# First edge pass of a graph network: vector work for two groups of 512 edges at a time, and eight message buffers

**Profiler page.** How to read it: one execution, slowest core, us unless ns; L and a number is a source line. 1 busy time by engine, 2 the same in 40 slices (tenths; PEclk the granted TensorE clock), 3 DMA queues, 4 the chain that set the end, 5 groups by cost and what they waited for, 6 DMA issues and landing times.

```text
span 2448.9 us, 60923 instructions
## 1 busy us (share of the span) xinstructions
PE 2017.1 (82%) x19505; PEld 1769.4 (72%) x19505; DVE 1617.7 (66%) x4221; ACT 958.7 (39%) x1452; POOL 1496.3 (61%) x1470
## 2 busy tenths in 40 slices
PE   4677777777777777788885999869999978999993
PEld 2466666666666666667764999859999877999983
DVE  8798899899999998899995678632222251222227
ACT  1377777777777778655553011120000021000000
POOL 0077666666666667777775001177777767777762
PEclk9788899898889889987787999979999988999995
DMA  8334444444444445333233777536666633666651
GB/s 262 119 117 150 137 143 147 143 141 140 146 146 141 142 145 164 98 86 87 84 85 116 270 274 271 199 102 221 223 216 217 210 131 107 223 221 216 218 162 54
DMA packets 184616, 396.15 MB, mean 162 GB/s; under 512 B 75367, under 2 KB 105669, under 8 KB 178239
## 3 DMA queue, kind: packets, MB, share of 16 engines
q1 hardware_dynamic: 139455, 300.74, 37.1%
q0 software_dynamic: 45056, 94.07, 11.9%
HBM read 257.42 MB, written 137.20 MB: 161 GB/s over the span
## 4 chain that ended last, share of the span: by engine, by line
PE 57%; DVE 15%; issue 11%; ACT 10%; POOL 4%; DMA 2%; DVEq 1%; ACTq 0%; POOLq 0%; SPq 0%
PE ps L1803 20%; PE ps L1883 7%; PE ps L1650 6%; PE ps L1787 5%; PE ps L1742 4%; PE ps L1680 3%; ACT middle L870 3%; PE ps L1628 2%; ACT root L890 2%; ACT middle L868 2%; PE ps L1656 2%; POOL ring L757 2%; DVE aggT L1141 1%; DVE aggT L1295 1%; DVE early L1315 1%
## 5 line engine op out<-in xcount | busy, mean ns | idle before, releaser
L721 POOL DMA_INDIRECT m_dram<-early,add_idx x832 | 872.5, 1049 | 454.6 <-issue 433.5
L1803 PE MATMUL ps<-middle,early 128*128 128x256 bf16 x4998 | 572.1, 274 | 0.0
L1803 PEld LDWEIGHTS ps<-middle,early 128*128 128x128 bf16 x4998 | 493.3, 101 | 55.6
L1372 DVE TENSOR_TENSOR aggT<-ps,aggT 128x32 f32 x576 | 110.6, 192 | 468.5 <-PE ps L1787 408.0
L1650 PE MATMUL ps<-early,wf 21*128 21x128 f32 x1664 | 273.4, 310 | 114.4 <-DVE middle L1242 48.0
L1650 PEld LDWEIGHTS ps<-early,wf 21*128 21x128 f32 x1664 | 231.5, 211 | 171.2 <-issue 133.0
L757 POOL DMA_INDIRECT ring<-h_dram,idx_stage x288 | 272.5, 946 | 87.6 <-issue 84.4
L757 POOL DMA_INDIRECT ring<-x_dram,idx_stage x288 | 272.3, 946 | 87.6 <-issue 83.0
L1680 PE MATMUL ps<-wf,middle 128*128 128x128 f32 x1664 | 280.7, 323 | 0.0
L1656 PE MATMUL ps<-ring,early 32*128 32x128 f32 x1664 | 276.6, 312 | 0.0
L1680 PEld LDWEIGHTS ps<-wf,middle 128*128 128x128 f32 x1664 | 250.2, 230 | 15.8 <-issue 5.2
(11 more groups left out here) (230 smaller groups left out, 3590.1 us busy)
## 6 DMA issues: line engine op xcount, KB each, us to landing
middle<-a_dram SPq DMA_DIRECT2D x102, 768.0 KB
a_dram<-root SPq DMA_DIRECT2D x119, 448.0 KB
root<-m_dram SPq DMA_DIRECT2D x33, 1254.0 KB, 5.8
middle<-a_dram SPq DMA_DIRECT2D x34, 832.0 KB
aggT<-m_dram SPq DMA_DIRECT2D x16, 1254.0 KB, 6.4
ring<-h_dram SPq DMA_DIRECT2D x832, 16.0 KB
m_dram<-early,add_idx POOLq DMA_INDIRECT x832
early<-in_edge_weight SPq DMA_DIRECT2D x103, 128.0 KB
```

The lines of the kernel that those rows point to most:

```text
L721: nc.gpsimd.indirect_dma_start(out=m_dram[:, :], out_offset=bass.IndirectOffsetOnAxis(ap=add_idx[:, v, j:j + 1], axis=0), in_=msg[:, v % 4 ...
L1803: ins = nc.tensor.matmul(ps[:, 1 - u // 4, 0:SPAN], xs[:, k, w, :], a_ring[:, w, :], start=w == 0 and k == 0, stop=w == NW - 1 and k == 2)
```

**Timings so far.**

| | before |
| --- | --- |
| time, median of 3 runs | 2450.0 us (2449.08 to 2454.08) |
| profiled execution: its time, its span | 2450.63 us, 2448.9 us |
| busy in the span: TensorE, VectorE, ScalarE, GpSimd | 82%, 66%, 39%, 61% |
| scatter of messages (L721), GpSimd | 832 DMAs, 872.5 us, 1049 ns each |

**Computes.**

```python
# ssp(v) = softplus(v) - log 2
h = x @ W_in + b_in
Wij = (ssp(f_ij @ Wf1 + bf1) @ Wf2 + bf2) * edge_weight[:, None]
agg = segment_sum(h[idx_j] * Wij, idx_i)            # idx_i = src, idx_j = dst
x = layernorm(x + ssp(agg @ Wo1 + bo1) @ Wo2 + bo2)
# twice, relu after each:
mean = segment_sum(x[src], dst) / max(count, 1)
y = relu(mean @ Wl.T + bl + x @ Wr.T)
x = layernorm(x + y)
```

**Modification.** Pairs of quads.

In the first pass, VectorE now writes these once for two quads, with twice the elements: in odd steps the near one-hot (`spread`) and the window one-hots (`win_hot`), in even steps the row numbers (`add_idx`) and the slot numbers, pairs, values and slot one-hots (`rank_pair`). The product and the sum over windows that give the rank of an edge stay one for each quad, but the sum now stands behind the window one-hots and the slot tables of the step. The message tile has eight buffers where it had four, and the source column is copied into it for four quads at once. The near rows have a place of their own, since the second half of the messages lies where they were. Semaphore counts follow.

```diff
-        spread = early[:, 0:1024].rearrange("p (b e) -> p b e", b=2)
+        spread_pairs = [early[:, a:a + 1024] for a in (0, 1664)]
...
-        msg = early[:, 8448:8448 + 16 * MF].rearrange("p (b j f) -> p b j f", b=4, j=4)
...
+        msg = [v.rearrange("p (b j f) -> p b j f", b=4, j=4) for v in (early[:, 8448:8448 + 16 * MF], middle[:, 4096:4096 + 16 * MF])]
...
+        last_rows = sb("last_rows", [P, 4, F])
+        near_rows = [middle[:, 6400 + 512 * b:6912 + 512 * b].rearrange("p (j f) -> p j f", f=F) for b in range(3)] + [last_rows[:, :, :]]
...
-        def scattered(eng, k, v, ago):
-
-            eng.wait_ge(added[0][v % 4], 64 * (2 * k + v // 4 + 1 - ago))
+        def near_spread(v):
+
+            a = 512 * (v % 2)
+            return spread_pairs[v // 2 % 2][AT_NEAR, a:a + 512]
+
+        def pairs_of(k, v):
+
+            return k * (U // 2) + v // 2 + 1
+
+        def scattered(eng, k, v):
+
+            eng.wait_ge(added[v // 4][v % 4], 64 * k)
...
-            def scatter(v, q):
-                pool.wait_ge(s["add_idx_ready"], q + 1)
+            def scatter(i, v, q):
+                pool.wait_ge(s["add_idx_ready"], pairs_of(i, v))
                 pool.wait_ge(s["x_ready"], q + 1)
                 pool.sem_inc(s["adds_begun"], 1)
                 for j in range(4):
                     nc.gpsimd.indirect_dma_start(
                         out=m_dram[:, :], out_offset=bass.IndirectOffsetOnAxis(ap=add_idx[:, v, j:j + 1], axis=0),
-                        in_=msg[:, v % 4, j, :], in_offset=None,
-                    ).then_inc(added[0][v % 4], 16)
+                        in_=msg[v // 4][:, v % 4, j, :], in_offset=None,
+                    ).then_inc(added[v // 4][v % 4], 16)
...
-                    nc.scalar.copy(rows[:, v % 4], windows(ps[:, 4, :])).then_inc(s["rows_sb"], 1)
+                    nc.scalar.copy(near_rows[v % 4], windows(ps[:, 4, :])).then_inc(s["rows_sb"], 1)
...
             def window_hot(out, tile0):
-                return pair_rows(out, src_pairs[:, bass.ds(tile0, 4), :], from_zero, 4, WW)
+                return pair_rows(out.rearrange("p b t w -> p (b t) w"), src_pairs[:, bass.ds(tile0, 8), :], from_zero, 8, WW)
...
-            def rank_edges(k, v, q, i, u, ph):
+            def rank_edges(v, q):
 
                 dve.wait_ge(s["cum_ready"], q + 1)
-                hw = win_hot[:, v % 4]
-                nc.vector.tensor_tensor(win_rank, hw, ps[:, 5, 0:4 * WW].rearrange("p (t w) -> p t w", w=WW),
+                if later(q, 1):
+                    dve.wait_ge(s["no_ready"], q)
+                nc.vector.tensor_tensor(win_rank, win_hot[:, v % 4], ps[:, 5, 0:4 * WW].rearrange("p (t w) -> p t w", w=WW),
                                         ALU.mult).then_inc(s["tab_read"], 1)
+
+            def rank_numbers(k, v, q):
+
                 dve.wait_ge(s["tab_read"], q + 1)
-                nc.vector.tensor_reduce(rank_no, win_rank, AX.X, ALU.add).then_inc(s["no_ready"], 1)
+                if v % 2 == 0 and later(q, 2):
+                    dve.wait_ge(s["add_idx_ready"], pairs_of(k, v) - 1)
+                nc.vector.tensor_reduce(rank_no[:, 4 * (v % 2):4 * (v % 2) + 4], win_rank, AX.X, ALU.add).then_inc(s["no_ready"], 1)
+
+            def rank_pair(k, v, q, slots):
+
+                pair = pairs_of(k, v)
+                two = slice((v - 1) % 4, (v - 1) % 4 + 2)
+                tiles = slice(4 * (v - 1), 4 * (v + 1))
+                vals = edge_vals[:, bass.ds(4 * (q - 1), 8), :, :] if slots else None
+
+                def slot_values(n):
+                    nc.vector.tensor_tensor(slot_vals[:, tiles, n, :].rearrange("p t (c k) -> p t c k", k=2),
+                                            win_hot[:, two].rearrange("p b t (c k) -> p (b t) c k", k=2),
+                                            vals[:, :, n, :].unsqueeze(2).broadcast_to([P, 8, WW // 2, 2]), ALU.mult)
+
+                if slots:
+                    if later(q, 2):
+                        dve.wait_ge(s["rh_ready"], pair - 1)
+                    if v == 1 and later(k, 1):
+                        dve.wait_ge(s["t_done"], k)
+                    slot_values(0)
                 dve.wait_ge(s["no_ready"], q + 1)
                 if later(q, U):
-                    scattered(dve, k, v, 2)
-                nc.vector.tensor_tensor(add_idx[:, v, :], rank_no, base_idx[:, bass.ds(4 * q, 4)], ALU.add).then_inc(s["add_idx_ready"], 1)
-                if ph["ranks"] if u else ph["build"]:
-                    dve.wait_ge(s["add_idx_ready"], q + 1)
-                    nc.vector.tensor_scalar(slot_no, add_idx[:, v, :], P - 1, None, ALU.bitwise_and).then_inc(s["slot_ready"], 1)
-                    if v == 0 and later(k, 1):
-                        dve.wait_ge(s["t_done"], k)
-                    vals = edge_vals[:, bass.ds(4 * q, 4), :, :]
-                    for n in range(2):
-                        nc.vector.tensor_tensor(slot_vals[:, 4 * v:4 * v + 4, n, :].rearrange("p t (c k) -> p t c k", k=2),
-                                                hw.rearrange("p t (c k) -> p t c k", k=2),
-                                                vals[:, :, n, :].unsqueeze(2).broadcast_to([P, 4, WW // 2, 2]), ALU.mult)
-                    dve.wait_ge(s["slot_ready"], 2 * q + 1)
-                    nc.vector.tensor_copy(slot_pairs, slot_no.unsqueeze(2).broadcast_to([P, 4, 2])).then_inc(s["slot_ready"], 1)
-                    dve.wait_ge(s["slot_ready"], 2 * q + 2)
-                    pair_rows(slot_hot[:, 4 * v:4 * v + 4, :], slot_pairs, from_zero, 4, P).then_inc(s["rh_ready"], 1)
+                    scattered(dve, k, v - 1)
+                    scattered(dve, k, v)
+                nc.vector.tensor_tensor(add_idx[:, v - 1:v + 1, :].rearrange("p v j -> p (v j)"), rank_no, base_idx[:, bass.ds(4 * (q - 1), 8)],
+                                        ALU.add).then_inc(s["add_idx_ready"], 1)
+                if slots:
+                    slot_values(1)
+                    dve.wait_ge(s["add_idx_ready"], pair)
+                    nc.vector.tensor_scalar(slot_no, add_idx[:, v - 1:v + 1, :].rearrange("p v j -> p (v j)"), P - 1, None,
+                                            ALU.bitwise_and).then_inc(s["slot_ready"], 1)
+                    dve.wait_ge(s["slot_ready"], 2 * pair - 1)
+                    nc.vector.tensor_copy(slot_pairs, slot_no.unsqueeze(2).broadcast_to([P, 8, 2])).then_inc(s["slot_ready"], 1)
+                    dve.wait_ge(s["slot_ready"], 2 * pair)
+                    pair_rows(slot_hot[:, tiles, :], slot_pairs, from_zero, 8, P).then_inc(s["rh_ready"], 1)
...
+                    if v % 4 == 0:
+                        if later(q, U):
+                            for b in range(4):
+                                scattered(dve, k, v + b)
+                        nc.vector.tensor_copy(msg[v // 4][:, :, :, F:F + 1],
+                                              src_lo[:, bass.ds(4 * q, 16)].rearrange("p (b j) -> p b j", j=4).unsqueeze(3))
                     dve.wait_ge(s["rows_sb"], q + 1)
                     dve.wait_ge(s["z2_ready"], q + 1)
+                    nc.vector.tensor_tensor(msg[v // 4][:, v % 4, :, 0:F], windows(ps[:, Z2["ordered"][v % 2], :]), near_rows[v % 4],
+                                            ALU.mult).then_inc(s["x_ready"], 1)
+                c = back(i, u, 1)
+                if c and u % 2:
+                    k, v, q = c
+                    dve.wait_ge(s[f"edge_rows_loaded{v // 2 % 2}"], 32 * (2 * k + v // 4 + 1))
                     if later(q, 4):
-                        scattered(dve, k, v, 1)
-                    nc.vector.tensor_tensor(msg[:, v % 4, :, 0:F], windows(ps[:, Z2["ordered"][v % 2], :]), rows[:, v % 4], ALU.mult)
-                    nc.vector.tensor_copy(msg[:, v % 4, :, F:F + 1], src_lo[:, bass.ds(4 * q, 4)].unsqueeze(2)).then_inc(s["x_ready"], 1)
-                c = back(i, u, 1)
+                        dve.wait_ge(s["rows_psum"], q - 2)
+                    nc.vector.scalar_tensor_tensor(spread_pairs[v // 2 % 2][AT_NEAR, :], rel_row[AT_NEAR, v % 4:v % 4 + 2, :].rearrange("p a e -> p (a e)"),
+                                                   near_col[AT_NEAR, :], weight_row[AT_NEAR, v % 4:v % 4 + 2, :].rearrange("p a e -> p (a e)"),
+                                                   ALU.is_equal, ALU.mult).then_inc(s["spread_ready"], 1)
                 if c:
                     k, v, q = c
-                    dve.wait_ge(s[f"edge_rows_loaded{v // 2 % 2}"], 32 * (2 * k + v // 4 + 1))
-                    if later(q, 2):
-                        dve.wait_ge(s["rows_psum"], q - 1)
-                    nc.vector.scalar_tensor_tensor(spread[AT_NEAR, v % 2, :], rel_row[AT_NEAR, v % 4, :], near_col[AT_NEAR, :],
-                                                   weight_row[AT_NEAR, v % 4, :], ALU.is_equal, ALU.mult).then_inc(s["spread_ready"], 1)
-                c = back(i, u, 1)
-                if c:
```

(37 more changed lines are left out.)

**Outcome.** Faster: a run takes 1.6% less time than it did.

| | before | after |
| --- | --- | --- |
| time, median | 2449.85 us | 2412.49 us (2409.15 to 2419.5) |
| ratio | | 0.9835, 95% interval 0.9818 to 0.9852 |
| profiled execution: its time, its span | 2450.63 us, 2448.9 us | 2419.5 us, 2417.7 us |
| scatters of messages on GpSimd, mean of 832 | 1049 ns | 1104 ns |

What follows compares the result with a forecast made beforehand. VectorE was taken to set the first 17 groups, and GpSimd's scatters after the change: 0.65 us on 136 quads, some 88 us at most, less some 15 us for TensorE, gave 2377 us, between 2352 and 2415.

Steps and rivals of the forecast that it cites:

- the most that could be gained: First 17 groups, bound by GpSimd after the change: 0.65 us on 136 quads, some 88 us at most.
- VectorE sets the step in the first groups, and two quads at a time save fixed costs: First 17 groups: eight operations done once for a pair save 0.65 us a quad; VectorE falls from 6.05 to about 5.1.
- The three saved copies of four are worth some 0.12 us a quad: VectorE, first 17 groups: dropping three of four column copies, 163 ns each, saves some 0.12 us a quad.
- GpSimd then stops the gain: First pass: with VectorE at about 5.1 us a quad, GpSimd's scatters become the bound, so not all the saving arrives.
- At its own pace, 5.4 us a quad: GpSimd's scatters: 6.1 us a quad early, 5.4 us later; the later figure is read as GpSimd's own pace.
- The last 72 quads gain nothing: End of the first pass: these quads already run at GpSimd's pace, so their time stays the same.
- TensorE takes back some 15 us: TensorE, with 4.6 us of work a quad at clock 0.89, will wait for less; some 15 us of gain lost.
- The way to no gain, a granted clock of 0.75 in the first groups: First groups: denser work lowers TensorE's clock from 0.89, a quad takes the old 6.1 us, 2451 us; within 0.2% 0.04.

**Why the prediction was right in direction and twice too large in size.**

The main cause of the measured outcome: working on two quads at a time took VectorE off the path in the first 17 of 26 groups, which fell from 823.5 to 763.3 us, and from there on GpSimd's scatters set the pace without a pause. The gaps between scatters in those groups, beyond 0.30 us each, had come to 88.6 us, just what the prediction took as the most that could be gained, and they went. But the same change joined the near one-hots of two quads into one instruction of 1274 ns with both tensor operands in SBUF, and a scatter that begins inside it waits, in nearly every case, until it is nearly done. Longer scatters cost 28 us in the first 17 groups and 18 us in the last nine (389.7 to 407.7 us), where VectorE had set nothing: 46 us, where the prediction took back 15. That leaves 42 us of gain in the pass of the profiled execution, and 37 us in the medians of all runs.

- *VectorE sets the step in the first groups, and two quads at a time save fixed costs.* Right. With the pair work alone, four message buffers and a copy for each quad, the kernel took 2419.7 us. With the eight buffers and the joined copies alone it took 2451.8 us, no gain against 2452.6 beside it. Nor was it the clock: with the pair work alone the granted clock was 0.90 from 400 to 840 us where it had been 0.89, and the first 17 groups took 771.1 us. One joined operation by itself, the near one-hot in the old kernel, made them no faster (827.5 us, at a granted clock of 0.84); why is open.
- *The three saved copies of four are worth some 0.12 us a quad.* Not seen as time: with the joined copies and the eight buffers alone the ratio to the kernel before is 0.999 (0.9971 to 1.0009).
- *GpSimd then stops the gain.* Right. Before, 104 gaps between scatters in the first 17 groups were over 0.35 us; after, none.
- *At its own pace, 5.4 us a quad.* This is the step that failed. The pace is not GpSimd's own; it hangs on what VectorE runs. It came to 763.3 / 136 = 5.61 us in the first 17 groups and to 407.7 / 72 = 5.66 us in the last nine. The mean scatter rose from 1049 to 1104 ns, 46 us in all, and 41 of them lie behind the near one-hot: scatters that began inside it took 47 us too long in sum, where it had been 6. The sum had no term for this.
- *The last 72 quads gain nothing.* They lost 18 us. With one operand of the near one-hot in PSUM, at the same 1274 ns (a kernel that leaves out the edge weights), they took 388.7 us: the whole loss went, and the time was 2385.5 us. With the one-hot in two halves they took 394.7 us, and the time was 2400.3 us.
- *TensorE takes back some 15 us.* Its reason didn't show: the scatters followed one another without a gap, so TensorE held them up nowhere, and from 400 to 840 us the granted clock rose from 0.89 to 0.94. The term stood by luck where the longer scatters belonged; without it the forecast would have been 2362 us, and 2412.5 us lies only 2.5 us inside the range as it is.
- *The way to no gain, a granted clock of 0.75 in the first groups.* It didn't come about. A milder form did when the near one-hot was made one quad at a time again: the granted clock was 0.85, the first 17 groups took 798.5 us, and the 27 us won in the last nine (380.9 us) were lost there; that the clock was the cause wasn't shown. The kernel took 2417.0 us.

The Trainium skill, SBUF — State Buffer, section "Who interferes with whom", says that a VectorE instruction with two SBUF inputs contends with a GpSimd instruction that reads SBUF, and that one with at most one such input, outside the two-port modes, doesn't. The traces agree: scatters that began inside the two-quad one-hot took 46.9 us too long in sum (103 of them), and 0.2 us (again 103) once one operand came from PSUM.

What stays open is how far the first 17 groups could fall. Without the wait behind the near one-hot they took 757.0 us, only 6 us less, since scatters were then held by another VectorE instruction with two SBUF operands, the one-hot of the destinations (51.2 us in place of 27.4); whether a limit on TensorE's side lies close behind wasn't tried.

**What to carry to other kernels.**

Before joining VectorE instructions to save their fixed cost, see what GpSimd does meanwhile. A scatter that it issued here was held by a VectorE instruction with two SBUF operands for nearly as long as that still ran: joining two near one-hots saved VectorE about 0.2 us (1274 ns in place of twice 744), and cost a single scatter up to 1.0 us. An engine's pace in a trace is its pace beside what then ran on the others; before taking it as a bound, look at whether its long instructions begin inside those of another engine. Where one operand could lie in PSUM, the wait went (46.9 to 0.2 us); where the instruction was cut in two, it shrank (to 22.4 us).

**What the runs showed of the hardware that was not expected.**

- An indirect DMA issued by GpSimd takes 0.958 us (median, before and after), or that and what is left of a VectorE instruction with two SBUF operands less 0.12 us. Over the eight profiles all 1817 scatters that began more than 0.1 us into such an instruction with more than 0.18 us of it left were held; of the 580 that began earlier, 312 were.
- TensorE's granted clock differed between kernels that give TensorE the same work a quad: from 400 to 840 us it was 0.94 with GpSimd's steady pace (315 scatters), and 0.85 where the near one-hot was made in every step (296 scatters). What sets it wasn't shown.
